# A gated recurrent block with a binary-weight FFN: the order of loads and ScalarE work at the seam, and packed weights of the small projections

**Profile.** The page is one execution under the profiler, slowest core; times in us unless marked ns, Lnnn a source line. Parts: engine busy times, 40 slices in busy tenths (PEclk is TensorE's granted clock), DMA queues, the critical chain, the costliest instruction groups (busy, mean ns, idle before and its releaser), DMA issues.

```text
span 1311.0 us, 22049 instructions
## 1 busy us (share of the span) xinstructions
PE 1284.8 (98%) x6288; PEld 1074.7 (82%) x6288; DVE 952.7 (73%) x1530; ACT 720.6 (55%) x1377; POOL 656.4 (50%) x837
## 2 busy tenths in 40 slices
PE   6999999999999999999999999997999999999998
PEld 5788888888888888888888888886888888888886
DVE  7898999999999999999999999983132322433442
ACT  5666666666666666666666666654543444422221
POOL 6477777677777776777777777772100000000001
PEclk9999999999999999999999999999999999999999
DMA  8378879887888797878897888779510101346643
GB/s 270 64 153 153 171 143 176 157 163 154 161 157 174 138 182 154 162 150 162 161 175 140 169 169 152 140 135 238 177 49 17 56 20 45 104 145 209 193 128 129
DMA packets 277130, 189.93 MB, mean 145 GB/s; under 512 B 168000, under 2 KB 204864, under 8 KB 276736
## 3 DMA queue, kind: packets, MB, share of 16 engines
q1 hardware_dynamic: 238064, 121.48, 34.9%
q0 software_dynamic: 39024, 67.92, 31.9%
HBM read 79.36 MB, written 42.08 MB: 93 GB/s over the span
## 4 chain that ended last, share of the span: by engine, by line
PE 87%; POOL 2%; DMA 2%; SPq 1%; DVE 1%; issue 1%; ACT 0%; POOLq 0%; DVEq 0%; ACTq 0%
PE bank L999 47%; PE bank L1513 13%; PE bank L1303 9%; PE bank L1290 8%; PE bank L1068 4%; PE bank L1044 4%; PE bank L1056 2%; DMA rq_win<-rq_scratch 1%; POOL rnorm L530 1%; SPq L420 0%; DMA rq_scratch<-rnorm 0%; POOL norms L526 0%; DMA rot_q<-swapped_q 0%; POOL rot_k L572 0%; DMA rq_scratch<-rot_q 0%
## 5 line engine op out<-in xcount | busy, mean ns | idle before, releaser
L1383 POOL TENSOR_TENSOR g_buf<-g_buf,up_raw 128x512 f32<-128x512 f32 x3 | 3.8, 1279 | 352.6 <-DVE g_buf L1443 352.6
L812 DVE SCALAR_TENSOR_TENSOR y_q<-u_q,cw_q,y_q 128x512 f32<-128x512 f32 x192 | 142.8, 744 | 49.6 <-ACT y_q L676 49.5
L1279 DVE TENSOR_TENSOR hid_lo<-relu,hid_hi 128x512 fp32r<-128x512 f32 x64 | 44.3, 692 | 165.9 <-ACT hid_hi L1271 165.9
L812 DVE SCALAR_TENSOR_TENSOR y_k<-u_k,cw_k,y_k 128x512 f32<-128x512 f32 x192 | 143.1, 745 | 1.2 <-ACT y_k L676 1.1
L812 DVE SCALAR_TENSOR_TENSOR y_v<-u_v,cw_v,y_v 128x512 f32<-128x512 f32 x192 | 143.0, 745 | 0.6
L572 POOL DMA_DIRECT2D rot_q<-swapped_q x128 | 107.7, 996 | 49.1 <-DVE swapped_q L835 36.3
L530 POOL TENSOR_TENSOR rnorm<-norms,neg_half 128x8 f32<-128x8 f32 x64 | 124.8, 1949 | 9.7 <-POOL norms L526 8.7
L572 POOL DMA_DIRECT2D rot_k<-swapped_k x128 | 107.6, 981 | 38.3 <-issue 23.5
L1267 ACT ACTIVATE relu<-bank,us_sb 128x512 f32<-128x512 f32 x64 | 44.1, 690 | 120.7 <-PE bank L1290 120.7
L526 POOL TENSOR_SCALAR norms<-norms 128x8 f32<-128x8 f32 x64 | 105.0, 1641 | 2.5 <-DVE norms L842 2.5
L1403 ACT ACTIVATE hid_hi<-o_raw 128x512 fp32r<-128x512 f32 x64 | 40.2, 630 | 116.0 <-PE bank L1513 109.6
(11 more groups left out here) (193 smaller groups left out, 3511.5 us busy)
## 6 DMA issues: line engine op xcount, KB each, us to landing
rot_q<-swapped_q POOLq DMA_DIRECT2D x128, 128.0 KB, 4.5
v_scratch<-y_v SPq DMA_DIRECT2D x64, 256.0 KB, 3.8
rot_k<-swapped_k POOLq DMA_DIRECT2D x128, 128.0 KB, 4.0
v_tok<-v_scratch SPq DMA_DIRECT2D x256, 64.0 KB, 3.8
o_scratch<-o_buf SPq DMA_DIRECT2D x64, 256.0 KB, 3.5
o_raw<-o_scratch SPq DMA_DIRECT2D x64, 256.0 KB, 3.7
down_raw<-down_raw POOLq DMA_DIRECT2D x63, 256.0 KB, 3.4
sq_sum<-out_sq POOLq DMA_DIRECT2D x62, 256.0 KB, 5.4
```

Source lines behind the costliest of these rows:

```text
L812: nc.vector.scalar_tensor_tensor(y[n][:, g % 2, :], u[n][:, g % 2, i:i + CH], cw[n][:, bass.ds(h * TAPS + i, 1)], y[n][:, g % 2, :], ALU.m ...
```

**Old kernel.**

| | before |
|---|---|
| time, median of 3 | 1312.52 us |
| the profiled execution's own time | 1312.82 us |
| its span in the trace | 1311.0 us |
| TensorE (PE) busy | 1284.8 us, 98% |
| VectorE (DVE) busy | 952.7 us, 73% |
| ScalarE (ACT) busy | 720.6 us, 55% |
| GpSimd (POOL) busy | 656.4 us, 50% |
| mean granted clock of TensorE | 0.997 |

**Task.**

```python
xn = layernorm(x)                                  # x: 1 x 2048 x 512, fp32
# attention part, 16 heads of 128
q, k, v = (causal_dwconv(silu(xn @ W), conv_w) for each of q, k, v)   # W: 512 x 2048
z, a, b = xn @ Wz, xn @ Wa, xn @ Wb                # Wa, Wb: 512 x 16, the small projections
q, k = rope(q), rope(k); q, k = q / norm(q), k / norm(k)
for s in range(4):                                 # lags
    attn = (q * lag(k, s)).sum(-1) * 128 ** -0.5
    out += (attn * sigmoid(lag(a, s) * b))[..., None] * lag(v, s)
out = out * rsqrt(mean(out * out) + 1e-6) * norm_w * silu(z)
s = out @ Wout
# FFN part
g = silu((relu(xn @ sign(up).T * up_scale) @ sign(down).T) * down_scale * output_scale)
return x + s * g
```

**Patch.** At the seam, SyncE issues the load of the last chunk's norm windows (`load_rq(G - 1)`) ahead of the loads of v and of the first down weights. ScalarE makes the second hidden tile ahead of `save_spill`, and squares the sums of chunk NC-2 ahead of the first `down_signs`; VectorE's `split_hidden(0, 1)` moves up likewise. In the small projections the weights' high parts (32 columns) and low parts (32 columns) are packed as the 64 columns of one operand: 8 matmuls for each chunk in place of 12. The result has 64 rows, its transposes are 64x64 and fill two PSUM banks, and VectorE adds the two halves in one more instruction ahead of the gates' products. The product of the weights' low parts with x's low part, left out before, is now part of the sum.

```diff
@@ on_sync, after the main loop
         load_rq(G - 2, NC, rq_late_in[0])
+        sp.wait_ge(rq_joined, NC - 2)
+        load_rq(G - 1, NC, rq_late_in[1])
         load_v(G - 1, NC - 1)
         env["load_down"](sp, 0)
-        sp.wait_ge(rq_joined, NC - 2)
-        load_rq(G - 1, NC, rq_late_in[1])
         env["load_down"](sp, 1)
@@ on_scalar, after the main loop
         ffn.hidden(0, 0)
+        ffn.hidden(0, 1)
         save_spill(G - 3, NC)
         silu_z(G - 1, NC - 1, bank_qv)
         square_out(NC - 3)
-        ffn.hidden(0, 1)
-        ffn.down_signs(0)
+        ffn.hidden(0, 2)
         save_spill(G - 2, NC + 1)
-        ffn.hidden(0, 2)
         for i in range(2):
             act.wait_ge(rope_added["q"][i], 16 * NC)
         square_out(NC - 2, late_sq[0])
+        ffn.down_signs(0)
+        ffn.hidden(0, 3)
         ffn.down_signs(1)
         save_spill(G - 1, NC + 2)
-        ffn.hidden(0, 3)
@@ on_vector, after the main loop
         ffn.split_hidden(0, 0)
+        ffn.split_hidden(0, 1)
         join_out(G - 3, NC)
...
-        ffn.split_hidden(0, 1)
@@ the small projections: weights (on_gpsimd, on_scalar)
-                nc.gpsimd.tensor_tensor(ab_lo[:, :, :], ab_raw[:, :, :], ab_hi[:, :, :].bitcast(fp32),
-                                        ALU.subtract).then_inc(abw_lo, 1)
+                nc.gpsimd.tensor_tensor(ab_w[:, :, AB:2 * AB], ab_raw[:, :, 0:AB],
+                                        ab_w[:, :, 0:AB].bitcast(fp32), ALU.subtract).then_inc(abw_lo, 1)
@@ project_ab
-                w, part = ((ab_hi, x_hi), (ab_lo, x_hi), (ab_hi, x_lo))[i // KT]
-                last = nc.tensor.matmul(ab_banks[g % 2], w[:, i % KT, :], part[:, i % KT, cols(g)],
-                                        start=(i == 0), stop=(i == TERMS - 1))
+                last = nc.tensor.matmul(ab_banks[g % 2], ab_w[:, i % KT, :],
+                                        (x_hi, x_lo)[i // KT][:, i % KT, cols(g)],
+                                        start=(i == 0), stop=(i == AB_TERMS - 1))
@@ the transposes of its result, and VectorE behind them
-                    last = nc.tensor.transpose(bank_ab[:, b * AB:(b + 1) * AB], ab_t[:, b * P:(b + 1) * P],
-                                               ident[0:AB, 0:AB])
+                    last = nc.tensor.transpose(bank_ab[:, b * 2 * AB:(b + 1) * 2 * AB],
+                                               ab_t[:, b * P:(b + 1) * P], ident[0:2 * AB, 0:2 * AB])
-                nc.vector.tensor_copy(ab, bank_ab.rearrange("p (b n) -> p b n", b=NB)).then_inc(ab_done, 1)
+                sums = bank_ab.rearrange("p (b n) -> p b n", b=NB)
+                nc.vector.tensor_copy(ab, sums[:, :, 0:AB]).then_inc(ab_done, 1)
+                dve.wait_ge(ab_done, 1)
+                nc.vector.tensor_tensor(ab, ab, sums[:, :, AB:2 * AB], ALU.add).then_inc(ab_done, 1)
```

More of the change, by code:

```diff
@@ L246, in attention @@
     unused = y["v"]
-    ab_raw, ab_hi, ab_lo = raw["z"], w_hi["z"], w_lo["z"]
-    ab_t = rot["q"][0:AB, 0:S]
+    ab_raw, ab_w = raw["z"], w_hi["z"]
+    ab_t = rot["q"][0:2 * AB, 0:S]
     ab = out_sq[:, :].rearrange("p (b n) -> p b n", b=NB)
@@ L254, in attention @@
     ab_banks = (banks2[0], banks2[1])
-    bank_ab, pick_banks = pair[:, 0:CH], (pair[:, CH:2 * CH], banks2[0])
+    bank_ab, pick_banks = pair[:, :], (banks2[1], banks2[0])
     HALF_NB = NB // 2
@@ L609, in ab_out @@
             act.wait_ge(ab_proj, g + 1)
-            nc.scalar.activation(ab_t[:, g * CH:(g + 1) * CH], ab_banks[g % 2][0:AB, :], ACT.Copy
+            nc.scalar.activation(ab_t[:, g * CH:(g + 1) * CH], ab_banks[g % 2][0:2 * AB, :], ACT.Copy
                                  ).then_inc(abt_done, 1)
@@ L632, in on_scalar @@
                 act.wait_ge(ab_in, 32)
-                nc.scalar.activation(ab_hi[:, :, :], ab_raw[:, :, :], ACT.Copy).then_inc(abw_hi, 1)
+                nc.scalar.activation(ab_w[:, :, :], ab_raw[:, :, :], ACT.Copy).then_inc(abw_hi, 1)
             act.wait_ge(turned_x, b + 1)
@@ L900, in step @@
                 dve.wait_ge(ab_turned, 1)
-                nc.vector.tensor_copy(ab, bank_ab.rearrange("p (b n) -> p b n", b=NB)).then_inc(ab_done, 1)
+                sums = bank_ab.rearrange("p (b n) -> p b n", b=NB)
+                nc.vector.tensor_copy(ab, sums[:, :, 0:AB]).then_inc(ab_done, 1)
+                dve.wait_ge(ab_done, 1)
+                nc.vector.tensor_tensor(ab, ab, sums[:, :, AB:2 * AB], ALU.add).then_inc(ab_done, 1)
                 nc.vector.memset(bx[:, NB, :, :], 0.0).then_inc(bx_done, 1)
-                dve.wait_ge(ab_done, 1)
+                dve.wait_ge(ab_done, 2)
                 dve.wait_ge(const_in, 16)
@@ L978, in on_tensor, with project_ab @@
         TERMS = 3 * KT
-        def project_ab(g, terms=range(TERMS)):
+        AB_TERMS = 2 * KT
+        def project_ab(g, terms=range(AB_TERMS)):
             if terms[0] == 0:
@@ L985, in project_ab @@
             for i in terms:
-                if i == 2 * KT:
+                if i == KT:
                     pe.wait_ge(lo_done, (g + 1) * BC)
-                w, part = ((ab_hi, x_hi), (ab_lo, x_hi), (ab_hi, x_lo))[i // KT]
-                last = nc.tensor.matmul(ab_banks[g % 2], w[:, i % KT, :], part[:, i % KT, cols(g)],
-                                        start=(i == 0), stop=(i == TERMS - 1))
-            if terms[-1] == TERMS - 1:
+                last = nc.tensor.matmul(ab_banks[g % 2], ab_w[:, i % KT, :],
+                                        (x_hi, x_lo)[i // KT][:, i % KT, cols(g)],
+                                        start=(i == 0), stop=(i == AB_TERMS - 1))
+            if terms[-1] == AB_TERMS - 1:
                 last.then_inc(ab_proj, 1)
@@ L1020, in on_tensor @@
         early, late = range(TERMS // 2), range(TERMS // 2, TERMS)
+        ab_early, ab_late = range(KT), range(KT, AB_TERMS)
         for b in range(NB):
@@ L1025, in on_tensor @@
             elif b in (BC + 3, BC + 4):
-                project_ab(0, early if b == BC + 3 else late)
+                project_ab(0, ab_early if b == BC + 3 else ab_late)
             elif b in (BC + 5, BC + 6):
@@ L1029, in on_tensor @@
             elif b in (BC + 7, BC + 8):
-                project_ab(1, early if b == BC + 7 else late)
+                project_ab(1, ab_early if b == BC + 7 else ab_late)
             elif b in (BC + 9, BC + 10):
-                project_ab(2, early if b == BC + 9 else late)
+                project_ab(2, ab_early if b == BC + 9 else ab_late)
         project_ab(3)
```

**Estimate beforehand.** TensorE, busy for 98% of the span, was taken as the bound, with time won only at the main loop's ends. 3.1 + 1.0 - 1.0 - 0.2 = 2.9 us gave 1309.6, stated as 1309.3 us, range 1307.0 to 1311.7.

**After the run.**

| | before | after |
|---|---|---|
| median of 8 runs each | 1313.03 us | 1309.37 us |
| lowest to highest | 1311.62 to 1316.39 us | 1307.50 to 1310.86 us |
| profiled execution, own time | 1312.82 us | 1309.88 us |
| its span | 1311.0 us | 1308.1 us |

A forecast was written before the change was run, and what follows sets the result against it.

The forecast's parts named there:

- the idle of 3.88 us before the last sums over values: Seam: TensorE's longest idle, ended by the square at 900.92; the earlier window load takes about 3.1 us of it away.
- one chain: Seam: earlier window load readies gates at about 894, VectorE's output ends near 897.4, then the square near 898.2.
- the square behind the down signs: Seam: the square, no longer behind 1.06 us of down signs, ends near 898.2 instead of 900.92.
- the last sums run faster after a short idle: Seam: 8 matmuls took 2.10 us after the long idle, 1.06 in the main loop; 1.0 us expected back.
- 1.0 us is given back because the next up weights are asked for later: Seam: up weights asked for near 899.3, not 898.4; signs end near 906, TensorE wants them at about 904.9.
- the down signs would be ready at about 899.3 us: Seam: first down signs done near 899.3 instead of 898.4, and only then are the next up weights asked for.
- 16 matmuls less in the first stage win nothing: Start: 3.7 us less TensorE work, but VectorE paces; 0.5 us earlier input against 0.7 us add, 0.2 us lost.
- a stall that might be absorbed: Seam: TensorE's 1 us stall for the up signs may be partly absorbed, so 1309.3 us instead of 1309.6.

**Why the prediction held, and which terms were off.**

Predicted were 1309.3 us and a range of 1307.0 to 1311.7; measured were 1309.37 us, 3.7 us under the kernel before. The main cause of the gain is the order of work at the seam: with the earlier load of the norm windows and the new order on ScalarE alone the kernel took 1310.1 us against 1313.56 us, 3.5 us less (interval 2.1 to 4.3), and with the packing alone 1312.84 us, a difference that its interval doesn't tell from none.

1. That the idle of 3.88 us before the last sums over values goes, by about 3.1 us: right. It fell to 0.47 us, because the last chunk's norm windows, issued at 890.3 us and not at 894.0, were used at 892.5 instead of 897.5 us.
2. That both moves matter: the forecast took them as one chain, and the runs bear it out. The earlier load alone gave 1313.25 us and the new order alone 1313.93 us, both against 1313.56 us. With the load alone ScalarE waits 5.88 us for the down weights, with the save that VectorE needs and the square behind it; with the order alone VectorE waits 5.56 us for the last gates. Taking away one wait left or lengthened the other. In the kernel before, the save was there 1.4 us before VectorE used it, so by that trace the load alone could have won at most about 1.4 us (an estimate); the times show none and don't exclude up to 1.8 us, nor up to 1.2 us for the order alone, but both together won 1.3 to 5.0 us more than the two added up. The forecast spoke of the square behind the down signs; with the load alone it was the save behind them that VectorE waited for, 2.50 us.
3. That the last sums run faster after a short idle, by 1.0 us: right in sum in this one profile, wrong in its place. From the start of the last sums to the start of the waits or matmuls behind them 1.74 us became 1.14, which is 0.6 us; another 0.4 us came in the first down matmuls, which took 5.70 instead of 6.11 us for 24 (906.38 - 0.80 - 899.88, and 909.51 - 903.40). The granted clock of the stretch from 883 to 905 us rose from 0.92 to 1.00: before, TensorE ran at the lower of its two levels, 1.2 GHz, after its idle of 3.88 us, and after the change it stayed at 2.4 GHz. The Trainium skill's page "TensorE: Matmul & The Clock Gate" (Part 1: The HAM clock gate) says that the throttled state is the default and activity releases it; the trace agrees, 2.10 us against 1.14 us for the same 8 matmuls. The timed runs put the term higher: their mean granted clock is 0.9972 for the kernel before (35 runs), 0.9975 and 0.9974 with the load or the order alone, and 0.9988 with both (12 runs). A difference of 0.0015 over 1311 us would be 2.0 us, an estimate that holds if all of it fell into TensorE's busy time.
4. That 1.0 us is given back because the next up weights are asked for later: right in kind and nearly in size. They were asked for at 899.70 us and TensorE waited 0.80 us for their signs.
5. That the down signs would be ready at about 899.3 us, just as the last sums end: this term was mis-sized. The down weights, issued at 893.57 us, took 5.0 us to land where they had taken 4.0 us before, the signs ended at about 899.6 us and TensorE waited 0.86 us for them, where the sum had nothing. The same load took 3.6 to 5.6 us in the seven profiles, so what slowed it isn't shown. Against it stands 0.4 us less wait before the last scores (1.79 to 1.37 us), which the sum had left out too. Together: 3.41 (square) + 0.60 + 0.41 (clock) + 0.42 (scores) - 0.86 - 0.80 = 3.18 us, and the trace shows 3.15 us for the stretch from the first `up` matmul to the fifth group of them.
6. That 16 matmuls less in the first stage win nothing, and 0.2 us is lost: right within what can be told. 16 matmuls at 0.23 us are 3.7 us, but TensorE then waits 0.84 and 0.64 us for VectorE's normalizing and 1.62 instead of 0.30 us for the gates' products. With the packing alone and VectorE's additional add left out that last wait was 0.87 us instead of 1.60, and still the kernel took 1312.63 us against 1313.31 us, ratio 0.9995 with an interval of 0.9985 to 1.0005. The add takes 0.7 us of the lead. That VectorE's pace takes most of what is left is read from the waits, and from its normalizing, which runs over 18.64 us from the fifth block to the last after the change and 18.76 us in a kernel that still has the 16 matmuls; no run with a faster VectorE shows it. Whether the packing wins up to 1.8 us or loses up to 0.9 us, the end of its interval on either side, stays open.

The seam's 3.5 us were forecast as 3.1, and the first stage's nothing as -0.2. That the time itself was hit within 0.1 us is luck: the forecast added 0.3 us to its sum of 2.9 for a stall that might be absorbed, without a number for it, and subtracted from 1312.52 us, the median of 3 runs, where 8 runs gave 1313.03 and 35 gave 1313.56. The two wrongly placed or missing terms, 0.4 us won before the last scores and 0.9 us lost for the down signs, partly cancelled, and a seam profiled with the same code took anything from 23.8 to 27.0 us.

**What to carry to other kernels.**

Where an engine waits long for one producer, list what else its consumer chain waits for in the same few microseconds: here two late events, a window load behind larger loads and a save behind signs that waited for weights, hid each other, and each fix alone showed no gain that could be told while both gave 3.5 us. A small load that a chain waits for goes ahead of large loads that are needed later, and an instruction that waits for a DMA stands in its engine's order behind what others wait for. Before matmuls are taken out of a stage, show that the engine that feeds the stage has time left: here 3.7 us of matmuls less gave nothing that could be measured.

**What the runs showed of the hardware.**

- A 16 KB window load that was issued ahead of the last v loads landed after 2.0 to 2.2 us in six of the seven profiles and after 4.4 us in the seventh. Issued behind the first 512 KB load of weights it landed after 3.1 to 5.0 us, in four profiles. The Trainium skill's page "DMA: Bandwidth & Descriptors" (Anatomy of one DMA) gives about 2.0 us as the fixed cost of a DMA, for the path through GpSimd; the shortest of these loads, issued by SyncE, agree with it.
- TensorE's 16 transposes of 64x64 took 1.20 us where 16 of 32x32 took 1.18 us before, and two of ScalarE's copies of 64 rows took 1.06 us where two of 32 rows took 1.05 us: the packed result's second half cost next to nothing on either engine.
- In kernels with the same first stage TensorE became faster at different points: in one profile the second group of 4 matmuls of 128x512 took 2.06 us (at 18.02 us), in another 1.22 us (at 17.79 us), which is 0.8 us for this group alone.
- TensorE's slow stretch at the seam cost less where a wait followed it: the mean granted clock of 883 to 905 us was 0.92 both before and with the packing alone. Before, the slow matmuls were the last sums and the down matmuls; with the packing alone they were the `up` matmuls ahead of the wait for the square, and that wait was 0.67 us instead of 3.88.
